# Local attention: a tile's ten value-layout transfers, issued by SyncE or by ScalarE

## Chip, core and metric

The kernel runs on one core of a Trainium2 chip. The metric is the device time of one execution in microseconds (us). TensorE does matmuls, VectorE, ScalarE and GpSimd do elementwise work, and SyncE does no arithmetic: here it only waits and issues DMA transfers. In the profile they are PE, DVE, ACT, POOL and SP; PEld is the weight load of a matmul, and a letter q behind a name (SPq) is that engine's instruction queue.

## What is computed

Input is a sequence batch of 4 x 1024 rows of 128 numbers. Two blocks come first (causal attention plus a small FP8 product, then full attention); the second half of the time goes to six layers of local attention and a gated feed-forward part. All is float32. The part that matters here:

```python
def look(t):   # keys or values of a window and of the one before it
    p = jnp.pad(t, ((0,0),(0,0),(1,0),(0,0),(0,0)))
    return jnp.concatenate([p[:, :, :nw], p[:, :, 1:]], axis=3)
...
qkv = shift_tokens(x) @ Wqkv          # 16 heads of 64, WINDOW = 32
bk2, bv2 = look(bk), look(bv)
sim  = einsum('bhwie,bhwje->bhwij', bq, bk2) * 8.0   (+ mask)
attn = softmax(sim)
out  = einsum('bhwij,bhwje->bhwie', attn, bv2)
x = out @ Wo + x
```

## The kernel before

`local_phase` walks 6 layers; in each, an attention stage over 32 tiles of 128 rows and then a feed-forward stage over the same tiles. The attention stage is a software pipeline: each engine runs its own list of pieces once per cycle, and a piece named with offset k works in cycle c on tile c + k. The lists are `TENSOR_ORDER` (L1069), `SCALAR_ORDER` (L1073), `VECTOR_ORDER` and `POOL_ORDER`; four cycles are one turn of a hardware loop. Every engine works through its list strictly in order, and semaphores tie the lists together.

The pieces, by name:

- X: TensorE transposes a tile's rows (L1435), ScalarE copies the result out (L1657).
- Q0, K0, V0, V1, K1, Q1: the six 128x512 products with Wqkv (L1440). ScalarE squares the Q and K ones (L1663) and copies the V ones into `lo_val` (L1669). VectorE (L1568 to L1570) and GpSimd (L1351) apply the rotary tables, GpSimd normalizes (L1377).
- TQ, TK: transposes of the normalized queries and keys (L1445), copied out by ScalarE (L1674, L1679).
- S: mask (L1455) and 128 small score matmuls (L1461); VectorE takes the row maximum and subtracts it (L1580, L1583); E: ScalarE's exponential (L1690).
- T1, T0: transposes of the probabilities (L1467), copied out by ScalarE (L1693).
- PV1, PV0: 64 small matmuls each of probabilities with `lo_vb` (L1478); VectorE divides (L1588, L1591).
- TZ1, TZ0: transposes of that result (L1483), copied by ScalarE (L1698); WO: product with Wo (L1488).

TensorE's outputs go to five shared banks of PSUM, and the table `BANK_OF` says which piece uses which. A piece may start on TensorE only when the earlier user of its bank has been copied out. V0, TQ0, T1, TK1 and X share bank 0, so TK1 on TensorE waits until ScalarE has copied T1 out.

`lo_vb` holds the values again in the layout that PV needs: a window of 32 rows with the window before it, at the partitions where that head's probabilities lie. It is filled by DMA from `lo_val`, on chip: ten transfers per tile (for each of two halves one of 32 partitions from the previous tile, one of 32 and three of 64 partitions from this tile, 2080 bytes a partition). `load_blocks` on SyncE waits for both V copies, and for PV's result of two tiles earlier (`zn_done`), and issues the ten (L1286, L1287, L1289). PV1 of the next cycle waits for their landing (L1471), and so does ScalarE before it overwrites `lo_val` (L1666, L1668). On SyncE `load_blocks` stands behind `load_rows`, four transfers that bring the shifted rows for X of a later tile (L1272 to L1275).

Of the kernel before, what the change touches and what calls it, by code (L numbers as in the profile page):

```python
# [13 lines left out]
P = 128  # L14
BATCH, SEQ, DIM = 4, 1024, 128
TILES = SEQ // P
ALL_TILES = BATCH * TILES
# [10 lines left out]
LOC_HD = 64  # L28
WINDOW = 32
# [990 lines left out]
def build(nc, dram, out):  # L1020
    with ExitStack() as ctx:
# [9 lines left out]
        with ExitStack() as cx:  # L1031
# [18 lines left out]
            with nc.Block() as block:  # L1050
# [20 lines left out]
                ("PV0", -1)]  # L1071

SCALAR_ORDER = [("TZ1", -2), ("X", 1), ("TZ0", -2), ("Q0", 1), ("RN", 0), ("V0", 0), ("E", -1), ("K0", 1), ("V1", 0),  # L1073
                ("T1", -1), ("T0", -1), ("TQ1", 0), ("K1", 1), ("TK1", 0), ("Q1", 1), ("TK0", 0), ("TQ0", 0)]

VECTOR_ORDER = [("PV0", -2), ("ROT2", 0), ("S", -1), ("ROT0", 1), ("ROT1", 1), ("WO", -2), ("SUM1", 1), ("SUM0", 1),
                ("PV1", -1), ("ROT3", 1), ("SUM3", 1), ("SUM2", 1)]
# [36 lines left out]
BLOCKS = P // WINDOW  # L1114
# [3 lines left out]
def local_phase(nc, keep):  # L1118

    UC = [(0, P), (P, P), (2 * P, DIM_INNER - 2 * P)]  # L1120
    with ExitStack() as ctx:
# [20 lines left out]
        val = [m.sb(f"lo_val{s}", [P, 2, PAIRS, VW]) for s in range(2)]  # L1142
        vb = [m.sb(f"lo_vb{s}", [P, BLOCKS, PAIRS, VW]) for s in range(2)]
# [47 lines left out]
        vb_loaded = [S(f"vb_loaded{k}") for k in range(2)]  # L1191
# [51 lines left out]
        with nc.Block() as block:  # L1243

            @block.sync
            def _(sp):
                for dst, src in ((ln, "ln"), (rotary, "lo_rotary"), (mask, "lo_mask"), (shift, "lo_shift")):
                    sp.dma_start(dst[:], keep.dram[src]).then_inc(loaded, 16)
                sp.dma_start(scales[:, 0:DEPTH], keep.dram["lo_scales"].rearrange("(a l) k d -> a l k d", a=1).broadcast_to([P, DEPTH, 4, LOC_HD])).then_inc(loaded, 16)

                def load_attention(l):
                    one = bass.ds(l, 1)
                    sp.dma_start(wqkv[:], keep.dram["Wqkv"][one].rearrange("a p n -> p (a n)")).then_inc(wa_loaded, 16)
                    sp.dma_start(wo[:].rearrange("p (k e) -> p k e", e=DIM),
                                 keep.dram["Wo"][one].rearrange("a (k p) e -> p (a k) e", p=P)).then_inc(wa_loaded, 16)

                def load_ff(l):
                    one = bass.ds(l, 1)
                    sp.dma_start(w1[:], keep.dram["W1"][one].rearrange("a p n -> p (a n)")).then_inc(wf_loaded, 16)
                    sp.dma_start(w2[:, 0:2 * P].rearrange("p (k e) -> p k e", e=DIM),  # L1260
                                 keep.dram["W2"][one, 0:2 * P].rearrange("a (k p) e -> p (a k) e", p=P)).then_inc(wf_loaded, 16)
                    sp.dma_start(w2[0:UC[2][1], 2 * P:], keep.dram["W2"][one, 2 * P:].rearrange("a p e -> p (a e)")).then_inc(wf_loaded, 16)
                    sp.dma_start(b1[:], keep.dram["b1"][one].broadcast_to([P, 2 * DIM_INNER])).then_inc(wf_loaded, 16)
                    sp.dma_start(b2[:], keep.dram["b2"][one].broadcast_to([P, DIM])).then_inc(wf_loaded, 16)

                def load_rows(l, tile, par):

                    n = l * ALL_TILES + tile
                    sp.wait_ge(xT_done, n + 1)
                    sp.nop(nofuse=True)  # L1270
                    now, before = at(keep.y_in, tile), at(keep.y_in, tile, 1)
                    sp.dma_start(rows[par][:, 0:HALF], now[:, 0:HALF]).then_inc(rows_loaded[par], 16)  # L1272
                    sp.dma_start(rows[par][1:113, HALF:], now[0:112, HALF:]).then_inc(rows_loaded[par], 16)
                    sp.dma_start(rows[par][113:P, HALF:], now[112:P - 1, HALF:]).then_inc(rows_loaded[par], 16)
                    sp.dma_start(rows[par][0:1, HALF:], before[P - 1:P, HALF:]).then_inc(rows_loaded[par], 16)  # L1275

                def load_blocks(l, tile, par):

                    n = l * ALL_TILES + tile
                    sp.wait_ge(val_done[0], n + 1)  # L1280
                    sp.wait_ge(val_done[1], n + 1)
                    sp.wait_ge(zn_done[0], n + 1)
                    sp.wait_ge(zn_done[1], n + 1)
                    for h in range(2):
                        o = LOC_HD * h
                        sp.dma_start(vb[par][o:o + WINDOW, 0], val[1 - par][P - WINDOW:P, h]).then_inc(vb_loaded[par], 16)  # L1286
                        sp.dma_start(vb[par][o + WINDOW:o + 2 * WINDOW, 0], val[par][0:WINDOW, h]).then_inc(vb_loaded[par], 16)  # L1287
                        for b in range(1, BLOCKS):
                            sp.dma_start(vb[par][o:o + 2 * WINDOW, b], val[par][WINDOW * (b - 1):WINDOW * (b + 1), h]).then_inc(vb_loaded[par], 16)  # L1289

                load_attention(0)
                sp.wait_ge(consts, 1)

                def layer(l, more):
                    load_rows(l, 0, 0)
                    load_rows(l, 1, 1)
                    load_ff(l)
                    with sp.Fori(0, ALL_TILES // 2 - 1) as i:
                        for par in range(2):
                            load_rows(l, 2 * i + par + 2, par)  # L1300
                            load_blocks(l, 2 * i + par, par)
                    load_blocks(l, ALL_TILES - 2, 0)
                    load_blocks(l, ALL_TILES - 1, 1)
                    sp.wait_ge(mid_done, (l + 1) * ALL_TILES + 1)
                    if more:
                        load_attention(l + 1)
                    sp.wait_ge(out_done, (l + 1) * ALL_TILES + 2)
                    sp.nop(nofuse=True)
                with sp.Fori(0, DEPTH - 1) as l:
                    layer(l, True)  # L1310
                layer(DEPTH - 1, False)
                for k in range(2):
                    sp.wait_ge(vb_loaded[k], 16 * VB_DMAS * DEPTH * ALL_TILES // 2)
                    sp.wait_ge(rows_loaded[k], 16 * ROW_DMAS * DEPTH * ALL_TILES // 2)
                sp.wait_ge(wa_loaded, 16 * WA_DMAS * DEPTH)
                sp.wait_ge(wf_loaded, 16 * WF_DMAS * DEPTH)
# [322 lines left out]
            def _(act):  # L1639
# [9 lines left out]
                def attention(l, tile, par, piece):  # L1649
# [14 lines left out]
                    elif piece in ("V0", "V1"):  # L1664
# [5 lines left out]
                                 bank.rearrange("p (j h d) -> p j h d", h=2, d=LOC_HD)).then_inc(val_done[g], 1)  # L1670
                        act.wait_ge(val_done[g], n + 1)
                        act.sem_inc(freed[b], 1)
                    elif piece in ("TQ0", "TQ1"):
                        act.copy(qT[par][:, QUAD * g:QUAD * (g + 1), :], bank.rearrange("p (j t) -> p j t", t=P)).then_inc(qT_done[g], 1)  # L1674
                        act.wait_ge(qT_done[g], n + 2)
                        act.sem_inc(freed[b], 1)
                    elif piece in ("TK0", "TK1"):
                        act.wait_ge(kprev_done, n + 1)
                        act.copy(kT[par][:, QUAD * g:QUAD * (g + 1), WINDOW:], bank.rearrange("p (j t) -> p j t", t=P)).then_inc(kT_done[g], 1)  # L1679
                        act.wait_ge(kT_done[g], n + 2)  # L1680
                        act.sem_inc(freed[b], 1)
                    elif piece == "RN":
                        act.wait_ge(clamped, n + 2)
                        act.activation(log_norm[:], norm[:], ACT.Ln).then_inc(log_done, 1)
                        act.wait_ge(log_done, n + 1)
                        act.wait_ge(rnorm_done, n + 1)
                        act.activation(guess[:], log_norm[:], ACT.Exp, scale=-0.5).then_inc(guess_done, 1)
                    elif piece == "E":
                        act.wait_ge(diff_done, n + 2)
                        act.activation(prob[:].rearrange("p j h k -> p (j h k)"), diff[:].rearrange("p j h k -> p (j h k)"), ACT.Exp, scale=QK_SCALE).then_inc(exp_done, 1)  # L1690
                    elif piece in ("T0", "T1"):
                        act.wait_ge(zn_done[g], n + 2)
                        act.copy(probT[:, QUAD * g:QUAD * (g + 1), :], bank.rearrange("p (j q) -> p j q", q=P)).then_inc(probT_done[g], 1)  # L1693
                        act.wait_ge(probT_done[g], n + 2)
                        act.sem_inc(freed[b], 1)
                    elif piece in ("TZ0", "TZ1"):
                        act.wait_ge(mid_done, n + 1)
                        act.copy(znT[:, QUAD * g:QUAD * (g + 1), :], bank.rearrange("p (j q) -> p j q", q=P)).then_inc(znT_done[g], 1)  # L1698
                        act.wait_ge(znT_done[g], n + 2)
                        act.sem_inc(freed[b], 1)  # L1700
# [122 lines left out]
```

## Time and profile before

| | us |
|---|---|
| median of 3 runs | 7121.8 (7111.3 to 13280.6) |
| the profiled execution, device time | 7115.1 |
| its span in the profile | 7112.9 |
| PE busy, share of the span | 87% |
| DVE busy | 65% |
| ACT busy | 50% |
| POOL busy | 38% |

The profiled execution and the median agree within 7 us; what is worked out from the profile is compared with both. A share over the whole span mixes stages. The local layers fill the span from about 3,060 us on, and one cycle of their attention stage is the unit in which the change acts: there are 32 tiles in each of 6 layers, 192 in all. Rows further down read as the profile prints them: a timeline row is start, length, engine, line, operation, output and input, and in brackets the idle time before it with what ended it.

### The profile page before, as it was taken

How to read it: one execution, taken by the hardware profiler on the slowest of the kernel's cores; microseconds unless marked ns; L12 is line 12 of the kernel's file. 1: busy time of each engine (PE TensorE's matmuls, PEld its weight loads, DVE VectorE, ACT ScalarE, POOL GpSimd, SP SyncE). 2: the span in 40 equal slices, each digit the busy share in tenths (PEclk: the TensorE clock that was granted, in tenths of full speed). 3: DMA queues.
4: the chain of work that ended last, by engine and by line, in shares of the span. 5: the costliest groups of instructions: out<-in, count | busy, mean ns of one | idle time of the engine just before them, and what ended most of it. 6: DMA issues, size and time to landing. Idle time of an engine off the chain costs nothing. (4 is left out here: it accounts for less than half of the span.)

```text
span 7112.9 us, 228571 instructions
## 1 busy us (share of the span) xinstructions
PE 6204.3 (87%) x80728; PEld 4111.6 (58%) x80728; DVE 4608.6 (65%) x10050; ACT 3550.3 (50%) x6690; POOL 2682.6 (38%) x3454
## 2 busy tenths in 40 slices
PE   4999999999388888878988998988889889888898
PEld 3777777777122222256665665666666656665666
DVE  4545545554577666557767776776777677777776
ACT  2545544444145666645545554555455445545553
POOL 2000000000200000056656665665666566666665
PEclk9999999999589999989999999999999999999999
DMA  0000000000000000032212221222122212212221
GB/s 26 0 0 0 0 1 0 1 0 2 0 1 1 0 0 0 0 95 67 70 34 73 66 72 36 72 69 71 34 68 71 57 47 70 70 44 63 69 68 41
DMA packets 215165, 259.77 MB, mean 37 GB/s; under 512 B 96414, under 2 KB 111516, under 8 KB 213404
## 3 DMA queue, kind: packets, MB, share of 16 engines
q1 hardware_dynamic: 214428, 248.66, 13.7%
q8 instruction: 620, 10.16, 0.6%
q14 instruction: 117, 0.96, 0.0%
HBM read 27.23 MB, written 4.19 MB: 4 GB/s over the span
## 5 line engine op out<-in xcount | busy, mean ns | idle before, releaser
L1440 PE MATMUL lo_ps<-lo_wqkv,lo_xT 128*128 128x512 f32 x2304 | 1134.0, 615 | 28.6 <-DVEq L1572 14.1
L1351 POOL TENSOR_TENSOR lo_rot<-lo_by_cos,lo_by_sin 128x512 f32<-128x512 f32 x768 | 968.5, 1272 | 473.7 <-DVE lo_by_sin L1570 456.0
L1568 DVE TENSOR_TENSOR lo_by_cos<-lo_ps,lo_tables 128x512 f32<-128x512 f32 x768 | 529.5, 689 | 388.2 <-ACT lo_square L1663 266.2
L897 DVE TENSOR_REDUCE fa_row_max<-fa_ps 128x1 f32<-128x512 f32 x1024 | 648.4, 685 | 141.5 <-PE fa_ps L784 138.8
L1377 POOL TENSOR_TENSOR lo_unit<-lo_rot,lo_rnorm 128x1024 f32<-128x1024 f32 x384 | 723.2, 1905 | 15.0
L970 ACT ACTIVATE fa_prob<-fa_ps 128x1024 f32<-128x1024 f32 x512 | 517.1, 1025 | 371.0 <-PE fa_ps L803 368.9
L333 PE MATMUL ca_ps_s<-ca_colT,ca_rowT 128*128 128x512 f32 (+3 forms) x1536 | 622.2, 516 | 26.9 <-issue 13.5
L1698 ACT COPY lo_znT<-lo_ps 128x512 f32<-128x512 f32 x384 | 225.4, 587 | 776.0 <-PE lo_ps L1483 776.0
L1440 PEld LDWEIGHTS lo_ps<-lo_wqkv,lo_xT 128*128 128x128 f32 x2304 | 401.5, 195 | 358.1 <-issue 283.4
L298 POOL COPY ca_wstage<-ca_wqkv 128x384 f32 (+1 forms) x33 | 16.8, 509 | 1527.3 <-PE ca_ps_m L321 1527.3
L362 PE MATMUL ca_ps_z<-ca_val,ca_probT 128*128 128x64 f32 x4608 | 579.5, 271 | 13.0 <-DVE ca_zn L429 12.4
L1663 ACT ACTIVATE lo_square<-lo_ps 128x512 f32<-128x512 f32 x768 | 456.4, 594 | 258.0 <-PE lo_ps L1440 173.4
L362 PEld LDWEIGHTS ca_ps_z<-ca_val,ca_probT 128*128 128x128 f32 x4608 | 558.5, 193 | 20.8 <-issue 18.1
L415 DVE TENSOR_REDUCE ca_row_max<-ca_ps_s 128x1 f32<-128x128 f32 (+7 forms) x512 | 387.7, 757 | 273.9 <-PE ca_ps_s L336 234.3
L478 ACT COPY ca_probT<-ca_ps_t 128x512 f32<-128x512 f32 (+3 forms) x512 | 259.1, 506 | 592.4 <-PE ca_ps_t L347 592.1
L1577 DVE TENSOR_REDUCE lo_sumsq<-lo_square 128x8 f32<-128x512 f32 x768 | 491.3, 681 | 89.0 <-DVE lo_by_sin L1570 48.5
L784 PE MATMUL fa_ps<-fa_colT,fa_rowT 128*128 128x512 bf16 x1024 | 412.4, 403 | 96.9 <-DVE fa_row_max L897 75.6
L1445 PEld LDWEIGHTS lo_ps<-ident,lo_unit 128*128 128x128 f32 x3072 | 358.1, 141 | 207.4 <-issue 191.1
L471 ACT ACTIVATE ca_prob<-ca_ps_s,ca_neg_max 128x128 f32<-128x128 f32 (+7 forms) x512 | 381.3, 745 | 190.3 <-DVE ca_neg_max L417 187.9
L1488 PEld LDWEIGHTS lo_ps<-lo_wo,lo_znT 128*128 128x128 f32 x3072 | 379.8, 195 | 98.5 <-issue 98.4
L1461 PE MATMUL lo_ps<-lo_kT,lo_qT 64*32 64x64 f32 x24576 | 335.3, 239 | 90.2 <-issue 88.9
L1445 PE MATMUL lo_ps<-ident,lo_unit 128*128 128x128 f32 x3072 | 400.2, 273 | 5.3 <-POOL lo_unit L1377 4.1
(189 smaller groups left out, 12109.5 us busy)
## 6 DMA issues: line engine op xcount, KB each, us to landing
lo_vb<-lo_val SPq DMA_DIRECT2D x1152, 130.0 KB
lo_vb<-lo_val SPq DMA_DIRECT2D x768, 65.0 KB
lo_wqkv<-in_Wqkv SPq DMA_DIRECT2D x6, 1536.0 KB, 6.6
lo_rows<-y_in SPq DMA_DIRECT2D x192, 32.0 KB
lo_rows<-y_in SPq DMA_DIRECT2D x192, 28.0 KB
lo_wo<-in_Wo SPq DMA_DIRECT2D x6, 512.0 KB, 7.6
lo_rows<-y_in SPq DMA_DIRECT2D x192, 3.8 KB
lo_rows<-y_in SPq DMA_DIRECT2D x192, 0.2 KB
```

The source lines that it names most:

```text
L333: last = pe.matmul(ps_s[:, u % 2, k:e], rowT[pl][:, h, t * P:(t + 1) * P], colT[pl][:, k:e], start=True, stop=not diag)
L362: last = pe.matmul(ps_z[:, 0:vd], probT[:, u % 2, j, :], val[pl][:, j, h * vd:(h + 1) * vd], start=(j == 0), stop=(j == blocks[u] - 1))
L784: pe.matmul(ps[:, S1 + half, :], rowT[par][:, h, t * P:(t + 1) * P], colT[par][:, h // 2, half * 512:(half + 1) * 512], start=True, stop=T ...
L897: dve.tensor_reduce(row_max[:, h, t, half:half + 1], ps[:, S1 + half, :], AX.X, ALU.max).then_inc(s1_read, 1)
L970: act.activation(prob[:, r % 2, 2 * pair:2 * pair + 2, :], ps[:, STB + 2 * pair:STB + 2 * pair + 2, :], ACT.Exp, scale=scale).then_inc(exp ...
L1351: pool.tensor_tensor(rot[:, c].rearrange("p h d -> p (h d)"), by_cos[:, c % 2], by_sin[:, c % 2], ALU.add).then_inc(rot_done[c], 1)
L1377: pool.tensor_tensor(unit[:, a:b].rearrange("p c h d -> p (c h) d"), rot[:, a:b].rearrange("p c h d -> p (c h) d"), rnorm[:, a:b].rearrang ...
L1440: last = pe.matmul(bank_of(piece), xT[par][:], wqkv[:, col:col + 512], start=True, stop=True)
L1445: last = pe.transpose(bank_of(piece)[:, j * P:(j + 1) * P], c[:, j * P:(j + 1) * P], keep.ident[:])
L1568: dve.tensor_tensor(oc, src, table(0, 0, LOC_HD), ALU.mult).then_inc(rot_parts[c], 1)
L1577: dve.tensor_reduce(sumsq[:, 8 * c:8 * c + 8], square[:, c % 2].rearrange("p (h d) -> p h d", d=LOC_HD), AX.X, ALU.add).then_inc(sumsq_don ...
L1663: act.activation(square[:, c % 2], bank, ACT.Square).then_inc(squared[c], 1)
```

## The change

SyncE no longer runs `load_blocks`. ScalarE's list has a new piece VB for the current tile, behind V1 (the second copy of the values) and ahead of T1, that makes the same four waits and issues the same ten transfers. Nothing else in what is transferred, computed or waited for is different.

```diff
-SCALAR_ORDER = [..., ("K0", 1), ("V1", 0),
-                ("T1", -1), ("T0", -1), ("TQ1", 0), ...
+SCALAR_ORDER = [..., ("K0", 1), ("V1", 0),
+                ("VB", 0), ("T1", -1), ("T0", -1), ("TQ1", 0), ...
@@ SyncE
-                def load_blocks(l, tile, par):
-                    ...
@@
                     with sp.Fori(0, ALL_TILES // 2 - 1) as i:
                         for par in range(2):
                             load_rows(l, 2 * i + par + 2, par)
-                            load_blocks(l, 2 * i + par, par)
-                    load_blocks(l, ALL_TILES - 2, 0)
-                    load_blocks(l, ALL_TILES - 1, 1)
@@ ScalarE
+                    elif piece == "VB":
+
+                        act.wait_ge(val_done[0], n + 1)
+                        act.wait_ge(val_done[1], n + 1)
+                        act.wait_ge(zn_done[0], n + 1)
+                        act.wait_ge(zn_done[1], n + 1)
+                        for h in range(2):
+                            o = LOC_HD * h
+                            act.dma_start(vb[par][o:o + WINDOW, 0], val[1 - par][P - WINDOW:P, h]).then_inc(vb_loaded[par], 16)
+                            act.dma_start(vb[par][o + WINDOW:o + 2 * WINDOW, 0], val[par][0:WINDOW, h]).then_inc(vb_loaded[par], 16)
+                            for b in range(1, BLOCKS):
+                                act.dma_start(vb[par][o:o + 2 * WINDOW, b], val[par][WINDOW * (b - 1):WINDOW * (b + 1), h]).then_inc(vb_loaded[par], 16)
```

## Rows read from the trace of the kernel before

**Rows 1.** The page, part 1: busy us, share of span, instructions.

```profile
PE 6204.3 (87%) x80728; PEld 4111.6 (58%) x80728; DVE 4608.6 (65%) x10050; ACT 3550.3 (50%) x6690; POOL 2682.6 (38%) x3454
```

**Rows 2.** Busy by stretch: PE, PEld, DVE, ACT, POOL, PEclk, DMA share, GB/s.

```profile
3305.10:3574.60 269.50, 245.42 (x5134) 173.35 (x5137) 195.60 (x365) 152.05 (x288) 168.54 (x190) 0.96 0.28 69
```

**Rows 3.** Line L1657 in 3300 to 3620: ns min/median/max, first and last start.

```profile
L1657 ACT COPY lo_xT<-lo_ps x17: 266/267/268, 3305.1 to 3574.6; 128x128 f32<-128x128 f32 x17
```

**Rows 4.** ACT, timeline of one cycle, V1 to the next V1.

```profile
3412.32 0.58 ACT L1669 COPY lo_val<-lo_ps 128x512 f32<-128x512 f32 x1
3413.84 0.59 ACT L1693 COPY lo_probT<-lo_ps 128x512 f32<-128x512 f32 x1 [0.94 <-PE lo_ps L1467]
...
3416.97 0.58 ACT L1679 COPY lo_kT<-lo_ps 128x512 f32<-128x512 f32 x1
...
3419.18 0.59 ACT L1674 COPY lo_qT<-lo_ps 128x512 f32<-128x512 f32 x1 [0.23 <-ACT lo_kT L1679]
...
3425.26 0.59 ACT L1698 COPY lo_znT<-lo_ps 128x512 f32<-128x512 f32 x1 [4.02 <-PE lo_ps L1483]
...
3429.44 0.58 ACT L1669 COPY lo_val<-lo_ps 128x512 f32<-128x512 f32 x1
```

**Rows 5.** Waits of ACT in 3305.1 to 3574.6: us in total, times, longest.

```profile
ACT lo_znT L1698 <- PE lo_ps L1483: 65.2, 32, 5.3
ACT lo_probT L1693 <- PE lo_ps L1467: 14.1, 16, 0.9
```

**Rows 6.** Waits of PE in the same stretch.

```profile
PE lo_ps L1483 <- issue: 12.4, 3, 4.4
PE lo_ps L1461 <- issue: 8.0, 6, 1.8
```

**Rows 7.** SyncE's queue, waits over the whole span.

```profile
SPq L1283 <- ACT lo_val L1669: 1009.2, 192, 10.1
```

**Rows 8.** The ten transfers' issue instructions: ns min/median/max, first and last start.

```profile
L1289 SPq DMA_DIRECT2D lo_vb<-lo_val x1152: 584/597/2247, 3077.5 to 6968.8; - x192
L1286 SPq DMA_DIRECT2D lo_vb<-lo_val x384: 537/576/2372, 3076.3 to 6964.9; - x192
L1287 SPq DMA_DIRECT2D lo_vb<-lo_val x384: 584/592/1776, 3076.9 to 6966.9; - x192
```

**Rows 9.** SyncE's timeline: a tile's first issue; first and last of two more.

```profile
3412.97 0.56 SPq L1286 DMA_DIRECT2D lo_vb<-lo_val  x1
...
3430.09 0.56 SPq L1286 DMA_DIRECT2D lo_vb<-lo_val  x1
...
3434.52 2.85 SPq L1289 DMA_DIRECT2D lo_vb<-lo_val  x3
...
3466.11 0.56 SPq L1286 DMA_DIRECT2D lo_vb<-lo_val  x1
...
3470.92 1.87 SPq L1289 DMA_DIRECT2D lo_vb<-lo_val  x3
```

**Rows 10.** PE, timeline: TQ1 and TK1 (x8); then behind a 4.37 us gap, and without one.

```profile
3414.94 1.04 PE L1445 MATMUL lo_ps<-ident,lo_unit 128*128 128x128 f32 x8
...
3440.99 1.11 PE L1483 MATMUL lo_ps<-ident,lo_zn 128*128 128x128 f32 x4 [4.37 <-issue]
...
3457.18 0.65 PE L1483 MATMUL lo_ps<-ident,lo_zn 128*128 128x128 f32 x4
...
3461.09 3.60 PE L1440 MATMUL lo_ps<-lo_wqkv,lo_xT 128*128 128x512 f32 x8
```

**Rows 11.** Busy by stretch around that gap, columns as in the stretch view above.

```profile
3438.00:3440.00 2.00, 0.00 (x0) 0.00 (x0) 1.38 (x3) 0.00 (x0) 0.49 (x2) 0.66 0.25 67
3440.00:3442.00 2.00, 1.01 (x5) 0.93 (x5) 0.75 (x3) 0.00 (x0) 1.08 (x1) 0.50 0.18 43
...
3444.00:3446.00 2.00, 2.00 (x89) 1.77 (x73) 0.81 (x1) 0.05 (x1) 0.00 (x0) 0.63 0.05 8
3446.00:3448.00 2.00, 2.00 (x6) 0.86 (x5) 1.92 (x3) 1.53 (x5) 0.06 (x1) 1.00 0.00 0
```

More of the change, by code:

```diff
@@ L1073 @@
 SCALAR_ORDER = [("TZ1", -2), ("X", 1), ("TZ0", -2), ("Q0", 1), ("RN", 0), ("V0", 0), ("E", -1), ("K0", 1), ("V1", 0),
-                ("T1", -1), ("T0", -1), ("TQ1", 0), ("K1", 1), ("TK1", 0), ("Q1", 1), ("TK0", 0), ("TQ0", 0)]
+                ("VB", 0), ("T1", -1), ("T0", -1), ("TQ1", 0), ("K1", 1), ("TK1", 0), ("Q1", 1), ("TK0", 0), ("TQ0", 0)]
 VECTOR_ORDER = [("PV0", -2), ("ROT2", 0), ("S", -1), ("ROT0", 1), ("ROT1", 1), ("WO", -2), ("SUM1", 1), ("SUM0", 1),
@@ L1275, in load_rows @@
                     sp.dma_start(rows[par][0:1, HALF:], before[P - 1:P, HALF:]).then_inc(rows_loaded[par], 16)
-                def load_blocks(l, tile, par):
[L1279 to L1289, printed above, removed]
                 load_attention(0)
```

## The prediction

> **What bounds the kernel now.** I read the page first, then the stretches, the lines, the waits and the timeline of one cycle. On the page PE is busy 87% of the span, ACT only 50% [rows 1]. That average says that ScalarE has time to spare; the question is whether it has it at the place where the ten issues are put.
>
> The unit is one cycle of the attention stage. ScalarE's copy of xT starts at 3305.1 and, 16 cycles later, at 3574.6 [rows 3]: 269.5 / 16 = 16.84 us a cycle. In that stretch PE is busy 245.42 us (15.34 a cycle, 91%) and ACT 152.05 (9.50 a cycle) [rows 2]. ACT is thus idle 16.84 - 9.50 = 7.34 us a cycle. The waits say where: 65.2 / 16 = 4.08 us ahead of the copies of TZ, for TensorE, and 14.1 / 16 = 0.88 us ahead of T1's copy, for the transposes of the probabilities [rows 5]. The other 2.38 us are gaps of 0.2 to 0.4 us between ScalarE's pieces.
>
> The timeline of a cycle shows a closed ring rather than one busy engine. ScalarE ends V1's copy at 3412.90, waits 0.94, copies T1 at 3413.84, and from there on TensorE and ScalarE answer each other down to TQ0's copy at 3419.18 [rows 4]. TQ0's copy is needed by S on TensorE, S and TZ0 come ahead of ScalarE's TZ0 copy at 3425.26 (the 4.02 us wait), and from that copy to V1's at 3429.44 ScalarE is nearly gapless [rows 4]. So ScalarE's slack between V1 and T1 is 0.9 us; the 4 us stand in another place, and what is late at T1 comes there late by as much. TensorE can't use the time: its TQ1 is finished half-way in the row of eight transposes at 3414.94 (about 3415.5) [rows 10], and the next piece, TK1, needs bank 0, that is T1's copy.
>
> SyncE is outside of the ring: it waits for the V copy 192 times, 1009.2 us, 5.3 us a tile [rows 7]. It issues at 3412.97, 0.07 us behind the V copy's end [rows 4, 9].
>
> **The change, part by part.** *Removed:* ten issues a tile from SyncE. Worth 0, since SyncE waits for ScalarE anyway. The transfers can't start earlier either: 0.07 us is all there is between copy and first issue. The row loads no longer stand behind the blocks; by the program they already come two tiles ahead of their use, and PE's largest waits are others [rows 6]. Worth 0; if that cover went, TensorE's X would be next to wait.
>
> *Added:* ten issue instructions on ScalarE between V1 and T1. Their medians are 576 ns (x2), 592 ns (x2) and 597 ns (x6) [rows 8]: 1.15 + 1.18 + 3.58 = 5.9 us, and some 0.04 us between each two makes 6.3. But some take up to 2.4 us [rows 8], so I take whole tiles: 3430.09 to 3437.37 and 3466.11 to 3472.79 [rows 9], that is 7.28 and 6.68 us, mean 7.0. No row shows a DMA issued by ScalarE. Bounds for it: below, next to nothing; above, the 2.4 us of the slowest issue each, 24 us, which is far from what even a bad tile shows. I take SyncE's own 7.0, because the work is the same. Only the part over the wait for T1 counts: 7.0 + 0.07 - 0.94 = 6.1 us a cycle.
>
> The Trainium skill (DMA: Bandwidth & Descriptors, "Issuing engines are not separate DMA queues") says that the time which a sequencer spends to start a DMA is usually small relative to the DMA. If it were small here, the ten would fit into the 0.9 us wait and the change would cost nothing. The rows on SyncE do not look small, and the skill's Perfetto Trace Analysis ("Per-instruction lifecycle") counts such a slice as time in which the sequencer is held.
>
> *What is late next:* behind VB on ScalarE stand T1, T0, TQ1, K1, TK1, Q1, TK0, TQ0. TensorE waits for T1's copy with TK1, PV1, Q1 and all behind them; VectorE waits for PV1, GpSimd for K1's rotary. Nothing passes the stall. The new waits of VB cost nothing: both V copies are ScalarE's own and done, and `zn_done` is of two tiles earlier, whose transposes TensorE has already made in this cycle.
>
> *TensorE's clock:* TensorE will stand still from about 3415.5 until T1's copy ends, 0.59 us behind its start at 3413.84 + 6.1 = 3419.94, so at about 3420.5: 5.0 us. Before, it had a 4.37 us gap once in four cycles, at the loop's turn. There the granted clock was 1.00, fell to 0.66 and 0.50 of 2.4 GHz in the gap (0.50 is the 1.2 GHz level) and was back at 1.00 only some 4 us after work resumed [rows 11]; four transposes took 1.11 us instead of 0.65 [rows 10]. I expect the fall in every cycle. Priced at the low level: TK1 +0.5, PV1 +0.2, Q1 +0.9 (3.60 / 4 [rows 10], doubled), TK0 +0.5, TQ0 +0.5, together 2.6 us. Of this 1.4 us are covered, because ScalarE needs TK1 only at its copy at 3416.97, 2.5 us behind T1's copy's end [rows 4], and TensorE has it ready after 1.1. So +1.2 us a cycle. Below it is 0 (the clock stays up); above, if the level stays low through TZ1, X and S as well, +3.5.
>
> The skill (Perfetto Trace Analysis, "Matmul Optimizations") says that matmul power follows utilization and asks for back-to-back batches, a rule against this change; the trace agrees by the 1.11 against 0.65 us.
>
> *Given back:* TensorE's gaps marked "issue" cost (12.4 + 8.0) / 16 = 1.3 us a cycle [rows 6]. I read them as instructions that aren't there in time. While TensorE stands still they can arrive, which may shorten the gaps inside S but not those of the loop's turn. Between 0 and 8.0 / 16 = 0.5; I take 0.4.
>
> Sum: 6.1 + 1.2 - 0.4 = 6.9 us a cycle, x 192 tiles = 1325 us. On the profiled execution's 7115.1 that is 8440; the median is 7 us above it, so 8447, rounded 8450. The cycle becomes 23.7 us.
>
> **The rivals.** *Ring without the clock (0.18).* TensorE's clock stays at 1.00, or the low stretch falls on pieces that wait anyway: 6.1 - 0.4 = 5.7, x 192 = 1094, 8215. Against it: the row behind the 4.37 us gap. *Low clock nearly all cycle, or slower issues than SyncE's (0.12).* 6.1 + 3.5 - 0.4 = 9.2, x 192 = 1766, 8890. For it: the gap is longer than the one on show. *ScalarE alone bounds (0.06).* If TensorE could go on in the stall, only ScalarE's sum would count: 9.50 + 2.38 + 7.0 = 18.88, +2.0 a cycle, 7510. Against it: TK1's bank. *The issue costs ScalarE almost nothing (0.05).* Under 0.9 us for ten it lies in the wait for T1: 7120, no change. Against it: 0.6 us each on SyncE. *Faster (0.03).* The issue is that cheap, and the gaps inside S vanish because the block transfers, which now run next to the row loads and S, end sooner: at most 0.5 x 192 = 96 us for them, and with the turn's gaps halved (0.4 more) 173, so 6950. It decides only if the ten issues take under 0.9 us.
>
> **How the numbers follow.** My own case has the remaining 0.56. Predicted is its 8450. The low clock's rival reaches to 8890, the ring without the clock down to 8215, and an issue stretch of 6.68 instead of 7.0 takes off another 60. The range 8150 to 8890 holds mine, the ring without the clock and half of the third, 0.80. A change of under 2% (142 us) can't be told from none here. Slower by more: 0.56 + 0.18 + 0.12 + 0.06 = 0.92; within: 0.05; faster: 0.03.
>
> **What would show it.** The ten issues stand on ACT's queue at 0.6 us each, and T1's copy starts 7.5 to 8 us behind V1's end. ScalarE's wait ahead of T1's copy is gone, its 4 us wait ahead of TZ0's stays. PE shows a gap of about 5 us ahead of TK1 in each cycle, with a granted clock of 0.50 in part of it and some 4 us behind; the mean clock of the stretch falls from 0.96 to about 0.85. ScalarE's copies of xT are 23 to 24 us apart. The feed-forward stages are unchanged. I am wrong in kind if ACT's queue shows issues far under 0.5 us, or if TensorE has another piece to do in the stall; wrong in size if the clock or the long issues differ.

## The result, and the profile after

| | before | after |
|---|---|---|
| median, us | 7116.6 | 8423.2 |
| ratio, 95% interval | | 1.185 (1.182 to 1.187) |
| span of the profiled execution | 7112.9 | 8421.6 |
| mean granted clock of TensorE | 0.95 | 0.89 |

The change costs 8423.2 - 7116.6 = 1306.7 us, that is 1306.7 / 192 = 6.81 us a tile. Forecast were 6.9 a tile and 8450 us, in a range of 8150 to 8890. One of the four executions of the kernel before took 13280.6 us; the interval leaves it out, the other seven lie within 30 us of their medians.

The page of the changed kernel, parts 1 and 5 (columns as before); the places answer to [rows 1] and to the waits in [rows 5]:

```profile
PE 6577.3 (78%) x80625; PEld 4315.9 (51%) x80728; DVE 4614.3 (55%) x10050; ACT 3557.0 (42%) x6690; POOL 2673.7 (32%) x3454
...
L1428 PE MATMUL lo_ps<-ident,lo_unit 128*128 128x128 f32 x3072 | 599.1, 345 | 965.3 <-ACTq L1690 960.6
...
L1688 ACT COPY lo_probT<-lo_ps 128x512 f32<-128x512 f32 x384 | 224.7, 585 | 1360.4 <-issue 1301.0
L1571 DVE RECIPROCAL lo_rden<-lo_ps 128x8 f32<-128x8 f32 x384 | 78.9, 205 | 1288.7 <-PE lo_ps L1461 1288.2
```

DVE, ACT and POOL are busy for within 0.4% of the time before; every busy share falls, since the span grows. What is new are three long idle times, of 1301, 961 and 1288 us: ScalarE ahead of T1's copy (L1688), which the profile calls "issue", since issuing DMA does not count as busy; TensorE ahead of its transposes TK1 (L1428), released by ScalarE's signal at L1690, T1's copy; and VectorE ahead of PV (L1571). It is one stall, seen from three engines; TensorE's share is shorter, as it still has work when the stall begins. PE's busy time grows by 6577.3 - 6204.3 = 373 us with no instruction added: slower matmuls.

Where this sits in a cycle, in ScalarE's timeline of the changed kernel, from V1's copy on (it answers to [rows 4]):

```profile
3405.47 0.58 ACT L1652 COPY lo_val<-lo_ps 128x512 f32<-128x512 f32 x1
3406.29 0.55 ACTq L1664 DMA_DIRECT2D lo_vb<-lo_val  x1
3406.87 0.61 ACTq L1665 DMA_DIRECT2D lo_vb<-lo_val  x1
3407.51 1.92 ACTq L1667 DMA_DIRECT2D lo_vb<-lo_val  x3
3409.46 0.62 ACTq L1664 DMA_DIRECT2D lo_vb<-lo_val  x1
3410.11 0.62 ACTq L1665 DMA_DIRECT2D lo_vb<-lo_val  x1
3410.75 1.91 ACTq L1667 DMA_DIRECT2D lo_vb<-lo_val  x3
3412.90 0.58 ACT L1688 COPY lo_probT<-lo_ps 128x512 f32<-128x512 f32 x1 [6.85 <-issue]
...
3417.86 0.60 ACT L1646 ACTIVATE lo_square<-lo_ps 128x512 f32<-128x512 f32 x1 [1.29 <-PE lo_ps L1423]
...
3419.32 0.58 ACT L1669 COPY lo_qT<-lo_ps 128x512 f32<-128x512 f32 x1 [0.23 <-ACT lo_kT L1674]
```

The ten issues take 3406.29 to 3412.66, 6.37 us; with 0.24 us before and 0.24 behind, T1's copy starts 6.85 us after V1's copy has ended, where it was 0.94 [rows 4]. The second thing to see is the way from T1's copy to TQ0's: 3419.32 - 3412.90 = 6.42 us against 3419.18 - 3413.84 = 5.34 before, 1.08 us more, most of it a wait for Q1's product. TensorE's timeline and the granted clock by stretch say why (they answer to [rows 10, 11]). First the same pieces in TensorE's timeline of the kernel before, then the changed kernel:

```profile
3415.91 0.87 PE L1478 MATMUL lo_ps<-lo_vb,lo_probT 64*32 64x65 f32 x64
3416.71 1.13 PE L1440 MATMUL lo_ps<-lo_wqkv,lo_xT 128*128 128x512 f32 x2
3417.67 1.04 PE L1445 MATMUL lo_ps<-ident,lo_unit 128*128 128x128 f32 x8
```

```profile
3413.58 1.12 PE L1428 MATMUL lo_ps<-ident,lo_unit 128*128 128x128 f32 x4 [5.02 <-ACTq L1690]
3414.63 1.20 PE L1461 MATMUL lo_ps<-lo_vb,lo_probT 64*32 64x65 f32 x64
3415.76 2.07 PE L1423 MATMUL lo_ps<-lo_wqkv,lo_xT 128*128 128x512 f32 x2
3417.62 1.28 PE L1428 MATMUL lo_ps<-ident,lo_unit 128*128 128x128 f32 x8
```

The columns are those of [rows 11]:

```profile
3408.00:3410.00 2.00, 0.56 (x5) 0.33 (x3) 1.29 (x3) 0.00 (x0) 1.92 (x3) 1.00 0.70 162
3410.00:3412.00 2.00, 0.00 (x0) 0.00 (x0) 0.00 (x0) 0.00 (x0) 0.88 (x1) 0.82 0.51 137
3412.00:3414.00 2.00, 0.42 (x2) 0.42 (x3) 0.00 (x0) 0.80 (x2) 0.00 (x0) 0.50 0.74 198
3414.00:3416.00 2.00, 2.00 (x69) 1.50 (x68) 0.14 (x1) 1.46 (x4) 0.00 (x0) 0.50 0.01 2
3416.00:3418.00 2.00, 2.00 (x4) 0.86 (x5) 1.72 (x5) 0.71 (x3) 0.00 (x0) 0.50 0.03 8
3418.00:3420.00 2.00, 2.00 (x75) 1.73 (x74) 1.77 (x5) 1.63 (x3) 0.60 (x2) 0.97 0.00 0
```

TensorE stands 5.02 us, all engines but GpSimd are at 0.00 in the middle of it, the granted clock falls to 0.50 (1.2 GHz) and comes back about 4.5 us after work has resumed. Q1's product takes 2.07 us there, and 1.13 at full clock, before the change as in fill_stall below. The cycle is no exception: over all tiles the mean granted clock in the 4 us behind T1's copy is 0.53, before the change 1.00.

### The profile page after: what moved, and what is told of

Its sections match the earlier page's. It is cut to its first block and busy times, and to the rows that moved or that the text cites. A ratio compares the mean times of both kernels' runs of the same rounds, so it can differ in the third digit from the quotient of the medians.

```text
span 8421.6 us, 228278 instructions
## 1 busy us (share of the span) xinstructions
PE 6577.3 (78%) x80625; PEld 4315.9 (51%) x80728; DVE 4614.3 (55%) x10050; ACT 3557.0 (42%) x6690; POOL 2673.7 (32%) x3454
## 5 line engine op out<-in xcount | busy, mean ns | idle before, releaser
L1428 PE MATMUL lo_ps<-ident,lo_unit 128*128 128x128 f32 x3072 | 599.1, 345 | 965.3 <-ACTq L1690 960.6
L1423 PE MATMUL lo_ps<-lo_wqkv,lo_xT 128*128 128x512 f32 x2304 | 1305.3, 693 | 53.1 <-ACTq L1671 26.7
L1428 PEld LDWEIGHTS lo_ps<-ident,lo_unit 128*128 128x128 f32 x3072 | 493.5, 184 | 1322.6 <-ACTq L1690 1004.8
L1688 ACT COPY lo_probT<-lo_ps 128x512 f32<-128x512 f32 x384 | 224.7, 585 | 1360.4 <-issue 1301.0
L1571 DVE RECIPROCAL lo_rden<-lo_ps 128x8 f32<-128x8 f32 x384 | 78.9, 205 | 1288.7 <-PE lo_ps L1461 1288.2
L1423 PEld LDWEIGHTS lo_ps<-lo_wqkv,lo_xT 128*128 128x128 f32 x2304 | 440.8, 216 | 394.2 <-issue 309.6
L1370 POOL TENSOR_TENSOR lo_kT<-lo_kT,lo_has_prev 128x256 f32<-128x256 f32 x192 | 117.7, 613 | 1574.5 <-ACT lo_kT L1674 1574.5
```

The lines of the kernel that those rows point to most:

```text
L1423: last = pe.matmul(bank_of(piece), xT[par][:], wqkv[:, col:col + 512], start=True, stop=True)
L1428: last = pe.transpose(bank_of(piece)[:, j * P:(j + 1) * P], c[:, j * P:(j + 1) * P], keep.ident[:])
```

## The experiments

My theory: a closed ring of TensorE and ScalarE, with 0.9 us of slack at the place of the issues. ScalarE's being held there sets the stall, and the granted clock is low behind the stall. The rivals: a price for each issue without slack; ScalarE's total work, wherever it is put; something in DMA itself (its queue, the transfers); and a low clock that costs nothing.

### How many issues

Three kernels give ScalarE the first 1, 5 or 8 of the ten transfers in VB and leave the others to SyncE:

```diff
-                    for h in range(2):
-                        ... ten sp.dma_start
+                    issue_blocks(sp, par, range(K, VB_DMAS))
@@ VB on ScalarE, same waits
+                        issue_blocks(act, par, range(K))
```

> One of the ten transfers of a tile is issued by ScalarE behind V1's copy, nine stay on SyncE. Theory (a closed ring with a little slack ahead of T1's copy): the profile of the changed kernel shows 0.24 us from V1's copy to the first issue, 0.65 us an issue, 0.24 us to T1's copy, against a wait of 0.94 us before; one issue is 0.24 + 0.65 + 0.24 - 0.94 = +0.2 us a tile, x 192 = +36 us: 7150, within 2% of before. Rival (every issue costs a tenth of the whole, no slack): +131 us, 7250, ratio 1.018.

> Five of the ten on ScalarE, five on SyncE. Theory: delay of T1's copy 0.48 + 5 x 0.65 - 0.94 = 2.8 us a tile; TensorE's gap ahead of TK1 is then 5.0 - 3.1 = 1.9 us and its granted clock stays at 1.00 there, so no clock term; 0.1 us given back: +2.7 x 192 = 520 us, 7640, ratio 1.073. Rival (cost in proportion, clock term included): half of 1309 us, 7770, ratio 1.092.

> Eight of the ten on ScalarE. Theory with the clock falling in the gap: delay 0.48 + 5.2 - 0.94 = 4.7 us, TensorE's gap 3.8 us, clock term up to 0.8, 0.3 given back: +5.2 x 192 = 1000 us, 8115, ratio 1.140. If the clock doesn't fall in a gap of this length: 4.4 x 192 = 845 us, 7960, ratio 1.119.

| issues on ScalarE | median, us | ratio (95%) | us a tile |
|---|---|---|---|
| 0 | 7120.4 | | |
| 1 | 7121.1 | 1.000 (0.999 to 1.001) | 0.0 |
| 5 | 7773.0 | 1.091 (1.089 to 1.093) | 3.4 |
| 8 | 8232.9 | 1.156 (1.154 to 1.158) | 5.8 |
| 10 (the change) | 8423.2 | 1.185 (1.182 to 1.187) | 6.8 |

One issue is free: the slack is there. In its ScalarE timeline T1's copy starts 0.99 us behind V1's, where it was 0.94, with the issue in between, and the profile still names TensorE's transposes as what ended the wait:

```profile
3384.32 0.51 ACTq L1214 DMA_DIRECT2D lo_vb<-lo_val  x1
3385.07 0.59 ACT L1705 COPY lo_probT<-lo_ps 128x512 f32<-128x512 f32 x1 [0.99 <-PE lo_ps L1473]
```

Five cost more than I expected (7773, not 7640) and came out where the proportional rival had put them. So five issues alone would not tell the two theories apart; one issue does, as the proportional rival had 7250 for it. Two reasons for the higher cost show in the half split's profile. First ScalarE's timeline:

```profile
3397.42 3.61 ACTq L1214 DMA_DIRECT2D lo_vb<-lo_val  x5
3401.25 0.59 ACT L1705 COPY lo_probT<-lo_ps 128x512 f32<-128x512 f32 x1 [4.07 <-issue]
```

SyncE's timeline of the same kernel:

```profile
3397.24 3.16 SPq L1214 DMA_DIRECT2D lo_vb<-lo_val  x5
```

Five issues take 3.61 us, 0.72 each, while SyncE issues its five at the same time; the first five of the changed kernel took 3406.29 to 3409.43, 3.14 us, with no other queue issuing. And TensorE's gap of only 2.1 us is followed by a low clock too. TensorE's timeline, then the stretches of that kernel:

```profile
3401.93 1.12 PE L1451 MATMUL lo_ps<-ident,lo_unit 128*128 128x128 f32 x4 [2.11 <-ACTq L1707]
```

```profile
3400.00:3402.00 2.00, 0.07 (x1) 0.07 (x2) 0.64 (x2) 0.59 (x1) 2.00 (x2) 0.96 0.97 229
3402.00:3404.00 2.00, 2.00 (x68) 1.67 (x68) 0.00 (x0) 1.34 (x3) 0.15 (x1) 0.50 0.73 181
3404.00:3406.00 2.00, 2.00 (x18) 1.03 (x8) 1.44 (x3) 1.05 (x3) 0.00 (x0) 0.68 0.02 2
```

This holds for about two tiles in three: over all tiles the mean granted clock in the 4 us behind T1's copy is 0.75.

Eight at 8232.9 lie above both of the forms that I had written down (8115 and 7960). There the mean hold, by the waits of that kernel, is 754.8 us in 126 cycles, 5.99 a cycle; less 0.9 that is 5.1, where I had expected 4.7, and the clock term comes on top.

### The clock, by itself

fill_stall keeps TensorE at work in the stall of the changed kernel; k5_fill does the same to the half split, with five matmuls for its shorter gap. Only the TensorE list differs:

```diff
-... ("TQ1", 0), ("TK1", 0), ...
+... ("TQ1", 0), ("FILL", 0), ("TK1", 0), ...
+                    if piece == "FILL":
+                        for k in range(12):      # 5 in k5_fill
+                            pe.matmul(ps[:, Z_BANK + 1, 288:512], keep.ident[:], wqkv[:, 0:224], start=True, stop=True)
```

> The changed kernel, with 12 extra matmuls of 224 columns on TensorE between TQ1 and TK1 (some 4.5 us, into columns of PSUM that nothing reads), so that TensorE does not stand still while ScalarE issues. They are work that is not in the reference's computation. Theory: the stall's length is set by ScalarE, so the extra work is free, the granted clock stays at 1.00 and the clock term of some 1.2 us a tile goes: 8423 - 1.2 x 192 = 8195, ratio to before 1.151. Rival (the low clock costs nothing, as it lies beside ScalarE's work): 8420, ratio 1.184.

> Five issues on ScalarE behind V1, five on SyncE, and five extra matmuls of 224 columns on TensorE (some 1.9 us, not part of the reference's computation) in its gap of 2.1 us ahead of TK1. Theory (in the half split too the low clock behind the gap costs part of the time): 7773 falls by 0.4 to 0.6 us a tile, to 7660 to 7695. Rival (it costs nothing at this length): 7773.

Adding 4.7 us of TensorE work to every cycle made the changed kernel faster: 8273.4 us, ratio 1.161 (1.159 to 1.163) to before, 149.8 us less than the change. k5_fill came to 7677.7, ratio 1.079 (1.076 to 1.081), against 7773.0, within what was expected; by the ratios, 1.091 and 1.079, that is some 88 us, by the medians 95. The clock in the 4 us behind T1's copy is then 0.99 in the mean, though in a few tiles it still falls to 0.50. TensorE's timeline of fill_stall:

```profile
3400.00 4.71 PE L1418 MATMUL lo_ps<-lo_wqkv,ident 128*128 128x224 f32 x24
3405.62 0.66 PE L1432 MATMUL lo_ps<-ident,lo_unit 128*128 128x128 f32 x4 [0.91 <-ACTq L1694]
3406.20 0.86 PE L1465 MATMUL lo_ps<-lo_vb,lo_probT 64*32 64x65 f32 x64
3407.32 1.13 PE L1427 MATMUL lo_ps<-lo_wqkv,lo_xT 128*128 128x512 f32 x2 [0.26 <-ACTq L1675]
```

TK1's transposes take 0.66 us again, not 1.12. The gain is 149.8 / 192 = 0.78 us a tile where I expected 1.2. The extra matmuls may also have taken something back: there is more of TensorE's "issue" idle time ahead of the score matmuls and the mask. In TensorE's waits over the whole span, first the changed kernel:

```profile
PE lo_ps L1444 <- issue: 48.8, 46, 2.0
PE lo_ps L1438 <- issue: 26.0, 111, 0.4
```

and fill_stall:

```profile
PE lo_ps L1448 <- issue: 118.2, 96, 1.9
PE lo_ps L1442 <- issue: 41.7, 149, 0.5
```

They are (118.2 + 41.7 - 48.8 - 26.0) / 192 = 0.44 us a tile more. If all of it is on the path, the clock's own price is 0.78 + 0.44 = 1.2 us; it lies between 0.8 and 1.2.

### Holding ScalarE without any DMA

The kernel before, SyncE issuing all ten, with copies in place of the issues:

```diff
+                    elif piece == "PAD":      # between V1 and T1
+                        for k in range(8):    # 10 in scalar_copies_10
+                            act.copy(pad[:], wqkv[:, 0:512]).then_inc(S("pad_done"), 1)
+                            act.wait_ge(S("pad_done"), 8 * n + k + 1)
```

> The kernel before (SyncE issues all ten), with eight copies of 128x512 on ScalarE between V1 and T1, each waiting for its own end, into a buffer that nothing reads: some 8 x 0.87 = 7.0 us in which ScalarE is held without any DMA. Theory (it is the holding of ScalarE at this place): as the changed kernel, +6.8 to 7.1 us a tile, 8420 to 8480, ratio 1.18 to 1.19. Rival (the cost is in DMA, its queue or the later start of transfers): much less than that, near 7120.

> The kernel before with ten copies instead of eight on ScalarE between V1 and T1 (into a buffer that nothing reads). Eight took 5.17 us, so ten take 6.46 and hold ScalarE as long as the ten DMA issues of the changed kernel. Theory (any holding of ScalarE at this place costs alike): 8420 to 8440, ratio 1.182 to 1.186, as the changed kernel. Rival (issuing DMA on ScalarE costs something besides the time it is held): clearly under 8420.

Eight gave 8114.4, ratio 1.140 (1.136 to 1.144), less than expected, because a copy takes 0.65 us there and not 0.87. ScalarE's timeline of the kernel with ten:

```profile
3380.26 6.47 ACT L1676 COPY lo_pad<-lo_wqkv 128x512 f32<-128x512 f32 x10
3386.95 0.59 ACT L1698 COPY lo_probT<-lo_ps 128x512 f32<-128x512 f32 x1 [0.22 <-ACT lo_pad L1676]
```

Ten copies hold ScalarE for 6.47 us, as the ten issues do for 6.37, and the kernel takes 8415.7 us, ratio 1.182 (1.179 to 1.185). The changed kernel has 8423.2 and 1.185. So the price is the holding of ScalarE at this place; issuing DMA from it has nothing of its own to add that could be measured. How fine that is: in the mean over the tiles T1's copy starts 6.99 us behind V1's with the issues and 6.80 with the copies, which would make 37 us, the medians differ by 8, and each interval is 18 to 21 us to either side.

### Another place on ScalarE

vb_after_x puts the ten issues where ScalarE waits longest, behind the copy of xT in the next cycle; k5_after_x does that with five, the other five staying on SyncE:

```diff
-SCALAR_ORDER = [("TZ1", -2), ("X", 1), ("TZ0", -2), ... ("V1", 0),
-                ("VB", 0), ("T1", -1), ...
+SCALAR_ORDER = [("TZ1", -2), ("X", 1), ("VB", -1), ("TZ0", -2), ... ("V1", 0),
+                ("T1", -1), ...
```

> All ten issues on ScalarE, but behind the copy of xT at the start of the next cycle (piece VB with offset -1), where ScalarE waits some 4.0 us for TensorE ahead of TZ0's copy. Theory (what counts is the slack at the place): 6.6 us of issues less 4.0 us of wait, +2.6 us a tile, and V0's copy just then finds the blocks landed; TensorE's gap stays under 2 us, no clock term: +2.6 x 192 = 500 us, 7615, ratio 1.07. Rival (ScalarE's total work, or the use of its DMA queue, is what costs): as the changed kernel, 8420, ratio 1.184. Second rival (the landing, 2.4 us behind the last issue, holds V0's copy): some 1.5 us a tile more, 7900.

> Five issues on ScalarE behind the copy of xT in the next cycle, five on SyncE as before. Theory (slack at the place): some 3.6 to 4.1 us of holding against a mean wait of 4.1 us that varies between 2 and 5.3 from cycle to cycle, so most of it is hidden: up to +0.7 us a tile, 7120 to 7260. Rival (ScalarE's total work counts, wherever it stands): as five issues behind V1, 7770.

The place matters: 8181.7, ratio 1.150 (1.147 to 1.153) against 1.185; with five 7369.5, ratio 1.035 (1.032 to 1.038) against 1.091. But both cost much more than I had expected (7615, and at most 7260). ScalarE's timeline of vb_after_x, one cycle:

```profile
3406.30 0.27 ACT L1640 COPY lo_xT<-lo_ps 128x128 f32<-128x128 f32 x1 [0.26 <-ACT lo_znT L1693]
...
3408.04 3.14 ACTq L1667 DMA_DIRECT2D lo_vb<-lo_val  x3
...
3414.64 0.59 ACT L1693 COPY lo_znT<-lo_ps 128x512 f32<-128x512 f32 x1 [8.08 <-issue]
```

The hold is 8.08 us, not 6.6: three issues take 3.14 us instead of 1.9. SyncE issues its row loads at that time, 3406.85 to 3410.61, but that can't be the whole reason. In k5_after_x five issues take 4.15 us (0.83 each), and SyncE's timeline, below it, has no issue between its last row load, ended at 3411.41, and its next blocks:

```profile
3412.44 4.15 ACTq L1214 DMA_DIRECT2D lo_vb<-lo_val  x5
3416.83 0.59 ACT L1710 COPY lo_znT<-lo_ps 128x512 f32<-128x512 f32 x1 [4.64 <-issue]
```

```profile
3410.85 0.56 SPq L1286 DMA_DIRECT2D lo_rows<-y_in  x1
3421.63 3.10 SPq L1214 DMA_DIRECT2D lo_vb<-lo_val  x5
```

What the long issues coincide with is told at the end.

The other side of the subtraction was wrong as well. I had taken 4.08 us of slack from [rows 5]. That group holds the waits of two pieces, TZ1 and TZ0, and the long ones of 4 to 5 us are largely TZ1's at the turn of the loop, ahead of the new place. ScalarE's timeline of the kernel before:

```profile
3408.19 0.59 ACT L1698 COPY lo_znT<-lo_ps 128x512 f32<-128x512 f32 x1 [2.82 <-PE lo_ps L1483]
...
3442.22 0.59 ACT L1698 COPY lo_znT<-lo_ps 128x512 f32<-128x512 f32 x1 [5.34 <-PE lo_ps L1483]
...
3445.95 0.59 ACT L1698 COPY lo_znT<-lo_ps 128x512 f32<-128x512 f32 x1 [2.51 <-PE lo_ps L1483]
```

The 5.34 is TZ1's. TZ0's are 2.82, 2.51 and the 4.02 of [rows 4], and 2.7 us in the mean of the 174 tiles whose TZ0 copy follows a copy of xT. In vb_after_x the gap ahead of TZ0's copy is 8.0 us in the same mean, 5.3 more, and T1's copy starts 0.3 later behind V1's than before (1.12 against 0.84 us). Together that is 5.6 us a tile, against the measured (8181.7 - 7119.3) / 192 = 5.5. In k5_after_x the gap is 4.4, which is 1.7 more, and T1's start is 0.4 earlier: 1.3, as measured (258.2 / 192 = 1.34). In vb_after_x TensorE now waits for ScalarE's TZ0 copy, which frees V1's bank, 4.26 us in its timeline:

```profile
3415.32 1.68 PE L1423 MATMUL lo_ps<-lo_wqkv,lo_xT 128*128 128x512 f32 x2 [4.26 <-ACTq L1695]
```

V1's product takes 1.68 us there, as at a low clock; what the clock costs in this kernel was not measured by itself. "ScalarE's total work counts, wherever it stands" is refuted by the five: the same number of issues costs 258 us in one place and 653 in the other. None of the versions beats the kernel before, whose SyncE does the issuing in nobody's way.

## Why the prediction was right

*The ring and its slack.* Right. One issue is free, more are not, and 6.5 us of copies do the same as the issues.

*The price of ten issues, taken from SyncE: 7.0 us.* It measured 6.37 us in the cycle shown, 6.85 with the gaps at both ends, and 7.00 in the mean (965.4 us in 138 cycles by ScalarE's waits between 3100 and 7000 us). Over the wait of 0.88 that makes 6.1 us a tile, as forecast. The term that I put at 0.07, from the copy's end to the first issue, was 0.24 on ScalarE, and there was another 0.24 behind the last, and the ten issues themselves take 6.53 us in the mean of all 192 tiles. So the 7.0 was right as a whole and not in its parts, and partly by luck: it rests on two tiles of SyncE, whose ten issues take 7.38 us in the mean of all 192. With that mean the forecast would have been 0.4 us a tile, some 70 us, higher, still in the range.

*The clock: 1.2 us.* The fall came as forecast, in the cycle shown with a gap of 5.02 us against 5.0, a clock of 0.50, and back about 4.5 us after; that it is no single case shows in the mean clocks. Its size is 1.08 us in the cycle shown and between 0.8 and 1.2 by the run that takes it away. Here, too, the two parts were off and made up for each other. Against the kernel before, TK1 took 0.46 us more (1.12 against 0.66), PV1 0.33 and Q1 0.94, but TK0 and TQ0 together only 0.24 and not 1.0, since the clock was back by then: 2.0 and not 2.6. And only 0.9 of it was covered, not 1.4; the delay came to ScalarE with Q1's product, not with TK1.

*Given back: 0.4 us.* TensorE's "issue" gaps ahead of S's matmuls fell from 88.9 to 48.8 us, at the turn of the loop from 148.3 to 134.6, ahead of the mask from 33.0 to 26.0: 60.8 / 192 = 0.3.

With these, 6.1 + 1.0 - 0.3 = 6.8 us a tile is what was measured; the 1.0 for the clock is what remains, inside its bounds.

*What would show it.* ScalarE's copies of xT are (3684.6 - 3301.9) / 16 = 23.92 us apart, forecast 23.7. In that stretch the mean clock is 0.84, forecast 0.85:

```profile
3301.90:3684.60 382.70, 280.05 (x5108) 191.21 (x5107) 198.35 (x368) 153.08 (x289) 169.40 (x192) 0.84 0.20 49
```

One sign missed. I had written that T1's copy would start 7.5 to 8 us behind V1's end; it was 6.85 in the cycle shown and 7.0 in the mean, which the sum itself (6.1 + 0.94) had said. Also, the 4.08 us of slack "ahead of TZ" was a mixture of two pieces. In the forecast nothing hung on it; in two experiments it did. The "gaps of 0.2 to 0.4 us" that the prediction fills the rest with hold waits for TensorE of up to 0.8 us as well; nothing hung on that either. ScalarE's wait ahead of TZ0 stayed, as forecast, though it was never 4 us in the mean: 2.35 us after the change, 2.7 before. The last feed-forward stage is unchanged: from the last y_mid to the last y_in 110.3 us, before 111.7.

The Trainium skill (DMA: Bandwidth & Descriptors, "Issuing engines are not separate DMA queues") says that starting a DMA usually takes little sequencer time beside the DMA itself. If that had meant ten issues inside the 0.9 us of slack, this change would have been free. Here an issue took 0.62 us of ScalarE, and the transfers landed 2.0 to 2.4 us after it (medians by size): smaller than the DMA, but ten in a row were no small thing. The Trainium skill's Perfetto Trace Analysis ("Per-instruction lifecycle") counts such a slice as time of a held sequencer. The trace agrees: 6.37 us of issues and 6.47 us of copies cost the same.

## What to carry to other kernels

Issuing DMA holds the engine that issues it, here 0.6 us a transfer, and busy shares don't show this time. Before moving issues to an engine with a low busy share, look for the wait at exactly that place of its list, one piece at a time and not as a mean over pieces of one line; what exceeds it is paid in full when the engines run in a ring. Here SyncE is the right issuer, though it stands waiting nearly all the time. And take the length of a run of issues from many tiles: the same ten took 6.29 us in one tile of the kernel before and 7.38 in the mean.

## What was not expected of the hardware

- Behind a gap of 2.1 us on TensorE the granted clock was at 0.50 (the half split); filling the gap with 1.9 us of unneeded matmuls made the kernel some 90 us faster.
- The same issue does not always take the same time. Before the change 228 of SyncE's 1920 block issues took over 0.8 us, and in the trace every one of them overlaps a packet of kind "instruction" (the queues q8 and q14 of the page, part 3); of the shorter ones one in ten does. In the changed kernel only 43 of ScalarE's 1920 are that long, and again all 43 overlap such a packet; so do all 160 of 960 in k5_after_x. This is a coincidence in time over all tiles; no run changed the instruction packets alone.
- A second queue that issues at the same time goes with long issues too, but not on both sides. In the half split 211 of ScalarE's 960 took over 0.8 us, and 161 of them overlap no instruction packet. Its five took 3.8 us in the mean; SyncE's five beside them took 3.4, as they do in k5_after_x, where ScalarE issues at another time. What the two share was not tried.
- Unneeded work can pay: 4.7 us of extra matmuls a cycle made the changed kernel 150 us faster.
